# Scores of the next step in the weights' stretch, and 1/z turned behind the value projection, in a gated attention and feed-forward kernel

### Which function is being tuned?

```python
def _chunk_abc(q, k, v, s):
    z = jax.lax.cumlogsumexp(s, axis=2)
    g = jnp.exp(jnp.concatenate([z[:, :, :1], z[:, :, :-1]], axis=2) - z)
    p = jnp.exp(s - z)
    ...
    def step_k(hk, x):                       # 64 x 64 state of each head
        hk = hk * g_t[:, :, None, :] + k_t[..., None] * p_t[:, :, None, :]
        return (hk, jnp.einsum('bhk,bhkm->bhm', q_t, hk))
    _, okT = jax.lax.scan(step_k, hk0, (qT, kT, pT, gT))
    pvT = jax.nn.softmax(okT, axis=-1)
    def step_v(hv, x):                       # 64 x 128 state of each head
        hv = hv * g_t[..., None] + p_t[..., None] * v_t[:, :, None, :]
        return (hv, jnp.einsum('bhm,bhmv->bhv', pv_t, hv))
    _, ovT = jax.lax.scan(step_v, hv0, (pvT, vT, pT, gT))
    return jnp.moveaxis(ovT, 0, 2)
...
o = o * jax.lax.rsqrt(jnp.mean(jnp.square(o), axis=-1, keepdims=True) + EPS) * g_norm_weight
o = o * (g * jax.nn.sigmoid(g))
x = _layernorm(x + o.reshape(b, t, VALUE_DIM) @ Wo)
x = _layernorm(x + feed_forward(x))          # silu gate, Hadamard transform, second matrix
```

### What was edited?

The score products of step n + 1 are issued in step n, ahead of the wait for pvT and of the products of e and pvT, in every step but the last of a group; the first step of a group still makes its own scores. The transposes of 1/z move behind the second half of the value projection, and on ScalarE the copy of v now comes ahead of the copy of 1/z. VectorE's program is unchanged.

```diff
--- before.py
+++ after.py
@@ -674,10 +674,10 @@
                 j = 0 if c < NC - 1 else 1
                 act.activation(ke[:, j:, :, :], bk_t[:, GM * j:].rearrange("p (j a t) -> p j a t", a=PAIRS, t=P),
                                ACT.Copy).then_inc(ke_ready, 1)
+                copy_unit("V", n, v_tok[:, :, :].rearrange("p h v -> p (h v)"))
                 act.wait_ge(rz_done, n + 1)
                 act.activation(rz[:, :, :], bk_u[:, 0:GM].rearrange("p (h m) -> p h m", h=HG), ACT.Copy)\
                     .then_inc(rz_ready, 1)
-                copy_unit("V", n, v_tok[:, :, :].rearrange("p h v -> p (h v)"))
                 if n >= SPLIT_FROM:
                     if c < NC - 1:
                         act.wait_ge(ke_ready, n + 1)
@@ -1331,6 +1331,14 @@
                     mm = pe.transpose(bk_t[:, P * h:P * h + P], ow[:, h, :], ident)
                 mm.then_inc(oT_done, 1)
 
+            def score_products(t):
+
+                for a in range(PAIRS):
+                    for e in range(2):
+                        r = slice(M * e, M * e + M)
+                        mm = pe.matmul(bk_ab[e][:, 0, a, :], kT[r, a, t], qT[r, a, t], start=True, stop=True)
+                mm.then_inc(qk_done, 1)
+
             warm_up()
             first_scores()
             def scores(i):
@@ -1403,13 +1411,15 @@
                     mm = pe.transpose(bk_t[:, 256 + P * a:256 + P * a + P], eT[:, a, t], ident)
                 mm.then_inc(ke_done, 1)
 
-                if n:
-                    pe.wait_ge(ep_ready, 2 * n)
-                for a in range(PAIRS):
-                    for e in range(2):
-                        r = slice(M * e, M * e + M)
-                        mm = pe.matmul(bk_ab[e][:, 0, a, :], kT[r, a, t], qT[r, a, t], start=True, stop=True)
-                mm.then_inc(qk_done, 1)
+                if c == 0:
+                    if n:
+                        pe.wait_ge(ep_ready, 2 * n)
+                    score_products(t)
+                if c == 0:
+                    turn_states(g)
+
+                by_token("V", n, range(KT // 2 if c else 0, KT))
+
                 if c:
                     pe.wait_ge(hv_ready, 2 * updates(g, c))
                 else:
@@ -1417,11 +1427,6 @@
                 for a in range(PAIRS):
                     mm = pe.transpose(bk_u[:, P * a:P * a + P], zT[:, a, t], ident)
                 mm.then_inc(rz_done, 1)
-                if c == 0:
-                    turn_states(g)
-
-                by_token("V", n, range(KT // 2 if c else 0, KT))
-
 
                 pe.wait_ge(qk_ready, 2 * (n + 1))
                 pe.wait_ge(ke_ready, n + 1)
@@ -1461,6 +1466,8 @@
                     project_y(n - 2, range(HG // 2, HG))
                 else:
                     by_token("G", n, range(KT - 1, KT))
+                if c < NC - 1:
+                    score_products(slice((c + 1) * P, (c + 2) * P))
                 pe.wait_ge(pvT_ready, n + 1)
                 for a in range(PAIRS):
                     for e in range(2):
```

### What did one profiled run look like?

The page is one execution under the profiler, slowest core; times in us unless marked ns, Lnnn a source line. Parts: engine busy times, 40 slices in busy tenths (PEclk is TensorE's granted clock), DMA queues, the critical chain, the costliest instruction groups (busy, mean ns, idle before and its releaser), DMA issues.

```text
span 621.1 us, 8348 instructions; the slowest of 8 cores (619.6 to 621.1 us)
## 1 busy us (share of the span) xinstructions
PE 605.2 (97%) x3236; PEld 507.2 (82%) x3236; DVE 388.2 (62%) x678; ACT 256.8 (41%) x428; POOL 175.3 (28%) x129
## 2 busy tenths in 40 slices
PE   6899999999999999999999999999999999999995
PEld 4688888888888888888888888888887988888884
DVE  4798979797856656466673666726678542333335
ACT  4456634435424332545425365244634342233311
POOL 0000000000100550627515355334842661444300
PEclk8999999999999999999999999999999999999998
DMA  7745342230430330202222021301220432331002
GB/s 222 228 141 168 113 142 84 102 102 1 156 115 1 102 98 4 69 1 68 69 69 69 2 67 35 102 25 43 87 85 6 133 128 74 101 102 35 0 0 69
DMA packets 22134, 50.02 MB, mean 81 GB/s; under 512 B 1744, under 2 KB 10064, under 8 KB 21456
## 3 DMA queue, kind: packets, MB, share of 16 engines
q1 hardware_dynamic: 13264, 41.10, 21.8%
q10 hardware_dynamic: 8832, 8.39, 4.4%
HBM read 44.24 MB, written 5.24 MB: 80 GB/s over the span
## 4 chain that ended last, share of the span: by engine, by line
PE 90%; DVE 4%; DMA 3%; issue 1%; SPq 0%; ACT 0%; DVEq 0%
PE bank L56 14%; PE bank L58 14%; PE bank L57 14%; PE bank L1273 4%; PE bk_ab L56 3%; PE bk_ab L58 3%; PE bk_ab L57 3%; PE bk_ov L1310 2%; PE bk_ok L1440 2%; PE bank L1278 2%; PE bk_ov L56 2%; PE bk_ov L58 2%; PE bk_ov L57 2%; DMA proj<-w2t 2%; PE bk_u L58 2%; PE bk_u L56 2%
## 5 line engine op out<-in xcount | busy, mean ns | idle before, releaser
L490 POOL TENSOR_TENSOR pack_lo<-stage,pack_hi 128x1024 fp32r<-128x1024 f32 x49 | 116.3, 2394 | 313.7 <-ACT pack_hi L540 295.1
L540 ACT ACTIVATE pack_hi<-stage 128x1024 fp32r<-128x1024 f32 x66 | 66.9, 1045 | 31.1 <-PE bk_ov L58 28.8
L56 PE MATMUL bank<-pack_hi,x_hi 128*128 128x512 f32 x124 | 52.6, 424 | 0.0
L58 PE MATMUL bank<-pack_hi,x_lo 128*128 128x512 f32 x124 | 48.9, 395 | 0.0
L57 PE MATMUL bank<-pack_lo,x_hi 128*128 128x512 f32 x124 | 48.6, 392 | 0.0
L56 PE MATMUL bank<-x_hi,pack_hi 128*128 128x512 f32 x116 | 45.5, 392 | 0.0
L58 PE MATMUL bank<-x_hi,pack_lo 128*128 128x512 f32 x116 | 45.2, 390 | 0.0
L57 PE MATMUL bank<-x_lo,pack_hi 128*128 128x512 f32 x116 | 45.1, 389 | 0.0
L760 DVE TENSOR_TENSOR proj<-proj 128x1024 f32<-128x1024 f32 x32 | 39.0, 1222 | 4.5 <-DMA proj<-w2t 3.9
L58 PE MATMUL bank<-ws_hi,pack_lo 128*128 128x512 f32 x88 | 34.3, 389 | 0.0
L56 PE MATMUL bank<-ws_hi,pack_hi 128*128 128x512 f32 x88 | 34.2, 389 | 0.0
(11 more groups left out here) (328 smaller groups left out, 1627.3 us busy)
## 6 DMA issues: line engine op xcount, KB each, us to landing
stage<-w SPq DMA_DIRECT2D x16, 512.0 KB, 4.0
stage<-wkv SPq DMA_DIRECT2D x12, 512.0 KB, 3.8
stage<-x_pre SPq DMA_DIRECT2D x11, 512.0 KB, 3.8
proj<-w2t ACTq DMA_DIRECT2D x4, 1024.0 KB, 6.7
w2f<-rows ACTq DMA_DIRECT2D x4, 1024.0 KB, 6.0
stage<-wg SPq DMA_DIRECT2D x8, 512.0 KB, 3.5
stage<-wo SPq DMA_DIRECT2D x8, 512.0 KB, 4.3
stage<-w2f SPq DMA_DIRECT2D x8, 512.0 KB, 3.9
```

The costliest lines, as they stand in the source:

```text
L56: pe.matmul(out, a_hi, b_hi, start=(start and n == 0), stop=False)
L58: last = pe.matmul(out, a_lo, b_hi, start=False, stop=(stop and n == len(terms) - 1))
L490: pool.tensor_tensor(lo[:, at], stage_of(name)[0][:, at], hi[:, at], ALU.subtract).then_inc(pack_ready, 1)
L540: act.activation(parts(name)[0][:, span(name)], raw[:, span(name)], ACT.Copy).then_inc(pack_hi_ready, 1)
```

### What were the times without the change?

| what | value |
|---|---|
| median of 3 runs | 622.98 us (622.69 to 623.36) |
| the profiled execution, its own time | 623.48 us |
| span of the profile, slowest core | 621.1 us (cores 619.6 to 621.1) |
| TensorE busy (PE) | 605.2 us, 97% |
| VectorE busy (DVE) | 388.2 us, 62% |
| ScalarE busy (ACT) | 256.8 us, 41% |
| GpSimd busy (POOL) | 175.3 us, 28% |
| chain that ended last, share of TensorE | 90% |
| granted TensorE clock, all cores | 0.993 to 0.998 of full |

### Did it help?

Run time went up by 0.65%.

The changed kernel takes 1.0065 times as long as before (95% interval 1.0054 to 1.0076), about 4.1 us more: 627.50 us against 623.36, medians of seven runs each.

What follows compares the result with a forecast made beforehand. TensorE was taken as the bound, with VectorE's chain to the mask limiting the gain: per joint 0.45 to 0.5 us less 0.22, about +0.26, twelve times, +3.1 us, giving 626.1 us, range 623.8 to 628.2.

Steps and rivals of the forecast that it cites:

- What bounds the place: In twelve steps not first of a group, VectorE's mask ends at 269.41, after TensorE would arrive (268.94): a 0.5 us wait.
- What the old place gives back: Between a step's first transpose and its softmax products, removing 0.65 us of scores gives back only 0.22 us.
- What the scores cost in the joined stretch: In the step before, eight more half-row products in a running stretch cost 0.45 to 0.5 us, at most 0.65.
- ScalarE's later copy of 1/z: On ScalarE, the later copy has cover, since softmax products follow before it is needed; no cost given.
- What joining saves: Placing the scores in a running half-row stretch, not a separate one, saves 0.15 to 0.2 us each.
- The rival: Half-row products pair at nearly no added pitch, VectorE gets ahead; each joint returns 0.15 us: 621.2 us; faster by over 0.2%: 0.08.

### Why was the prediction right, with one term missing?

The prediction was 626.1 us with a range of 623.8 to 628.2, 3.1 us more than before. The changed kernel took 1.0065 times the time before, about 4.1 us more, 3.4 to 4.7 by the interval.

The main cause: taking the scores out of their old place let TensorE reach the softmax products 0.8 us earlier at the second step of a group (2.04 us behind the first transpose of the step in place of 2.84, measured with the mask out of the way), but these products still waited for VectorE to mask the scores, and VectorE's mask stands behind work that had not moved. So the old place gave back only 0.22 us, while the scores cost 0.45 us in the new one. With only VectorE's order changed, the mask ahead, the kernel took 0.9956 of the time before (621.00 us against 623.56). The direction and this cause were foreseen; one term of the sum was missing.

- **What bounds the place: right, and the main cause.** The claim was that VectorE's chain of state products, update of the state hv, reduction of the squares and mask of the scores ends later than TensorE would now arrive. After the change TensorE waits for the mask in all twelve steps that are not the first of a group, 5.9 us in total; a wait of 0.5 each was foreseen. With the mask alone put ahead of the hv update on VectorE, the changed kernel took 621.00 us against 623.56 before; with only the reduction (0.7 us) put behind the mask, 622.22 against 623.27. With the score products alone moved it took 628.83 us, with the 1/z transposes alone moved 623.74, both against 623.56: the loss comes from the scores' move, and it is a loss only because the mask stayed behind other work.
- **What the old place gives back: right.** 0.22 us of 0.65 was foreseen (2.84 to 2.62 us between the first transpose of the step and the softmax products), and 2.62 to 2.63 was measured. At the last step of each group it was 0.18, since the distance before was only 2.80 there.
- **What the scores cost in the joined stretch: right.** The scores were put right beside the other half-row products of the step before (matmuls on 64 of the 128 rows). 0.45 to 0.5 us was foreseen, 0.45 was measured (1.09 us for sixteen, 0.64 for eight).
- **ScalarE's later copy of 1/z: right.** No wait of TensorE for it shows in the trace of the changed kernel.
- **Restart after the wait: missing.** The sum counted the wait up to the start of the softmax products and let them run as before. Before the change their weights were loaded at 269.46 us while other matmuls ran, for a matmul at 269.68; after it, load and matmul start together at 270.13, when the wait ends, and the first pair takes 0.33 us instead of 0.22. The stretch of softmax products is 0.10 to 0.11 us longer in each of the twelve steps, 1.3 us. With the mask put ahead on VectorE, the wait and this 0.1 us go together at the second and fourth steps. The balance against 3.1 us: 1.3 more for the restart, 0.3 to 0.4 less since the scores cost 0.45 and not 0.48, 0.2 more for the four last steps, about 4.3 in all. The Trainium skill, "TensorE: Matmul & The Clock Gate", section "Architectural detail: the array is 16× 32×32, not 1× 128×128", says that TensorE's queue can pull weight loads ahead of matmuls in flight. The trace before the change agrees (269.46 for 269.68), and the one after it shows that behind this wait the load was not ahead.
- **What joining saves: too small.** For each of the twelve steps, 0.15 to 0.2 us was taken, as the difference of 0.65 and about 0.48. With the two half-row stretches put apart again the kernel took 1.0145 times the time before (633.06 us), 5 us more than the changed one, 0.4 us for each. The estimate left out what a stretch costs its neighbours: the two transposes ahead took 0.31 us to the next start where they took 0.13, and the wide matmul behind 0.34 where it took 0.32. The miss did not reach the sum, because what the old place gives back was fixed by the mask and not by TensorE's own work; it only made the way to the faster side look weaker than it is. The Trainium skill, "TensorEngine Tiling (Array Packing)", section "Key Properties", says that a change of the tiling mode drains TensorE. The trace agrees in kind: from the last small matmul of one mode to the first of the other 0.2 us pass both ways, within one mode about 0.1.
- **The rival was wrong in its condition, and near in its number by luck.** A time of 621.2 us was given for the case that the half-row products add nearly nothing and VectorE gets ahead. VectorE does not by itself, as its program has a fixed order, and the products add 0.45 us. With that order changed by hand the time is 621.0, but by other terms: at the second step of a group the old place then gives back 0.80 us, at the last 0.98, and at the third only 0.28, since ScalarE's copy of the transposes is the next to be waited for. The prediction did not name this copy.

The moved transposes of 1/z gave nothing alone (623.74 us against 623.56). 0.14 us was won at the last step of each group, where they had waited for hv; 0.05 was lost at the second and third, where they and the first wide matmul each take a little more in the new order; the two nearly cancel.

VectorE's new order was not measured in the kernel before, where TensorE never waited for the mask.

### What carries over to other kernels?

When work leaves a place on the busiest engine, ask which other engine's chain ran beside it and with how little room; here 0.27 us of 0.65. The chain's fixed order is the thing to change first: a piece whose inputs now come early should stand ahead of the pieces whose inputs come late, in idle time. Then look for the next chain behind it, here ScalarE's copy. By the traces of this kernel, count 0.1 us of restart for a TensorE wait; and price a half-row stretch with its neighbours, since by itself it took 0.65 us and in its place 0.85.

### What did the runs show of the hardware?

- A stretch of eight fp32 matmuls over 64 rows (128 columns) takes 0.64 us alone, sixteen in a row 1.09: 0.056 us for each one added, where 128-row transposes of the same width take 0.11 each. The rest of a stretch, 0.2 us, is paid once per stretch. Between the transposes of pv and a wide matmul such a stretch added 0.85 us in all.
- Wherever full-row and half-row matmuls followed each other in the attention steps, in either order, the weight load started with the matmul (within 0.01 us); the second eight of the joined stretch had theirs 0.11 us ahead, in all twelve steps that have one.
- After a wait for VectorE's mask the first two 128x128 fp32 matmuls took 0.32 to 0.33 us to the next start, with the weight load at the same start, instead of 0.22. After a wait for ScalarE's copy (with the mask put ahead, third step of a group), where the load was 0.03 us ahead, they took 0.29 to 0.30.
- The first 128x512 matmul behind small ones took 0.32 us to the next start behind full-row transposes, 0.34 behind a half-row stretch, and the following ones 0.23.
